# Low-rank factors split flat and carried to their bands through memory, and a first normalization in one VectorE instruction

## The chip, the cores and the metric

The kernel runs on one core of a Trainium2 chip. The metric is the device time of one execution in microseconds (us). Engines are called PE (TensorE), ACT (ScalarE), DVE (VectorE), POOL (GpSimd) and SP (SyncE, which here only issues DMAs). "L919" is line 919 of the kernel before.

## The reference, cut to what matters

Four sublayers are applied to x (1024 tokens of 512 values), each as x + layernorm(f(layernorm(x))). The change touches only the first: a transformer-like block whose seven weight matrices are stored as 4-bit codes with block scales, and every one of whose products has a low-rank addition of rank 16.

```python
def _dequant(codes, scales):
    w = NF4[codes]                              # table of 16 values
    return (w.reshape(O, I // 64, 64) * scales[:, :, None]).reshape(O, I)
def _lin_lora(x, W, A, B):
    return einsum('bsh,oh->bso', x, W) + einsum('bsr,or->bso', einsum('bsh,rh->bsr', x, A), B)
q, k, v = (_lin_lora(x, W, A, B) for W, A, B in ...)
attn = (q + k + v) / 3.0
x1 = x + _lin_lora(attn, ...)                   # o
h = silu(_lin_lora(x1, ...)) * _lin_lora(x1, ...)   # g, u: 512 -> 1792
out = x1 + _lin_lora(h, ...)                    # down: 1792 -> 512
```

The other three sublayers (experts of low rank, attention with 32 heads, a mixture of 8 experts) come later and are not edited.

## The kernel before, in words

**Numbers.** Every matrix operand is split into two float16 halves, high = fp16(v) and low = fp16(v - high), and a product is three matmuls (high*high, high*low, low*high). The high half is made by ACT (`high`, L630), the low half by DVE.

**Weights of the first sublayer.** The weights come as 29 tiles of 128 x 1024 int32 codes: tiles 0 to 7 for q, k, v, o (two each), 14 for g and u, 7 for down. For each tile n: SP loads the codes (`load_codes`, L472) and the scales (`load_scales`); DVE begins the table look-up with two instructions (`warp`, L906 and L908); ACT continues it with six Prelu instructions (`line`, L644); DVE multiplies by the scales (`scaled`, L919); DVE adds the low-rank product that PE made (`add_lora`, L966 to L973, q, k and v being summed first in tiles 0 to 5); ACT makes the high half (`w_high`), DVE the low half (`w_low`, L924). PE's first product with the weights, ("m", 0, 0), waits for `w_low` of tiles 4 and 5.

**The low-rank product.** `lora(n)` on PE (L1300) multiplies two 96-row operands out of L16. L16 has three bands of 32 partitions: for the A factors high, low, high, for the B factors high, high, low, so that one matmul over 96 rows gives all three products. Before, DVE and POOL clear L32 (128 x 9472 float32, L609 and L899), SP then loads each of the 14 factor tensors into three bands (`load_lora`, L494: 24 DMAs of LORA_1, later 18 of LORA_2), ACT converts all 128 rows to float16 (`lora_high`, L651, in two halves of two instructions), and DVE overwrites band 1 of A and band 2 of B with the low halves (`lora_low`, L932, 32 rows, in two halves). SP waits for both clears ahead of LORA_1, which it issues between the second half of x and codes 4.

**The first norm.** For each of 8 token tiles DVE takes the moments (`x_moments`, L938, L940), ACT the root (`x_deviation`, L675), DVE the reciprocal and the product -mean/deviation (`x_norm`, L946 and L948), ACT applies both (`x_normed`, L683), PE transposes the tile (L1268), ACT and DVE split it (`t_high`, L630; `t_low`, L889).

**What sets the order.** Each engine runs its own list in program order and waits on semaphores. The lists are written by a loop over quarter steps qq, four to a pair of weight tiles. In quarter 0 of pair p DVE scales pair p - 1 and adds its low-rank product, in quarters 1 and 2 it warps pair p + 1, in quarter 3 it makes the low halves of pair p - 1; ACT runs three of the twelve `line` instructions of pair p in each quarter and converts pair p - 1 in quarter 2. Before, the other work stands at these steps:

```python
ACT: x_deviation 3, 7   x_normed 5, 9   lora_high 6, 13   t_high 7, 11
DVE: x_moments 2, 6     x_norm 4, 8     lora_low 7, 14    t_low 7, 11
PE:  lora(4), lora(5) at 10, ahead of the transposes of tiles 4 to 7 at 10; "m" from 16
```

From qq = 16 on PE's products are placed by planned costs (PE_US, Q_US); these are not edited. POOL only clears buffers and makes masks, and issues no DMA. SP's list is a fixed order of loads; `load_scales(3)` waits for `scaled` of tile 0 and stands ahead of codes 6 and 7.

Of the kernel before, what the change touches and what calls it, by code (L numbers as in the profile page):

```python
# [16 lines left out]
F16 = mybir.dt.float16  # L17
# [3 lines left out]
ALU = mybir.AluOpType  # L21
# [3 lines left out]
P = 128  # L25
T = 1024
TT = T // P
D = 512
# [6 lines left out]
R = 16  # L35
# [100 lines left out]
def sandwich(nc, I, out):  # L136
    ctx = ExitStack()
    with ctx:
# [40 lines left out]
        OW = [grid(56 * K, KC, D, F16), grid(60 * K, KC, D, F16)]  # L179
        L32 = at(64 * K, LA_N + LB_N)  # L180

# [70 lines left out]
        RS = {k: small(slots[k], 1) for k in norms}  # L252
        NM = small(slots["A", "x"], 1)
        OFF = small(TT, 1)
# [125 lines left out]

        LORA_1 = ("a_q", "a_k", "a_v", "a_o", "b_q", "b_k", "b_v", "b_o")
        LORA_2 = ("a_g", "a_u", "a_down", "b_down", "b_g", "b_u")
        LORA_COLS = (((0, LA["gu"]), (0, LB["gu"])), ((LA["gu"], LA_N), (LB["gu"], LB_N)))
        lora_loads = []
        for name, row, col, n in (("a_q", 0, LA["qk"], D), ("a_k", R, LA["qk"], D), ("a_v", 0, LA["v"], D),
                                  ("a_o", 0, LA["o"], D), ("a_g", 0, LA["gu"], D), ("a_u", R, LA["gu"], D),
                                  ("a_down", 0, LA["down"], INTER), ("b_q", 0, LA_N + LB["qk"], D),
                                  ("b_k", R, LA_N + LB["qk"], D), ("b_v", 0, LA_N + LB["v"], D),
                                  ("b_o", 0, LA_N + LB["o"], D), ("b_down", 0, LA_N + LB["down"], D)):
            lora_loads.append((name, row, lambda p, col=col, n=n: L32[p:p + R, col:col + n]))  # L390
        for g, name in enumerate(("b_g", "b_u")):
            lora_loads.append((name, g * R, lambda p, g=g: L32[p:p + R, LA_N + LB["gu"]:LA_N + LB["down"]]
                               .rearrange("p (c g o) -> p c g o", c=OC // 2, g=2)[:, :, g, :]))


        def duo(p):
# [44 lines left out]


        q_dram = [nc.dram_tensor(f"q_half{i}", (D, T), F16, kind="Internal").ap() for i in range(2)]
        k_dram = [nc.dram_tensor(f"k_half{i}", (HD, T), F16, kind="Internal").ap() for i in range(2)]
# [15 lines left out]
        def _(sp):  # L460
# [28 lines left out]

            def load_lora(names, sem):  # L490
                for g in range(3):
                    for name, row, dst in lora_loads:
                        if name in names:
                            sp.dma_start(dst(32 * g + row), I[name]).then_inc(S(sem), 16)  # L494

            def load_piece(i):
# [25 lines left out]
            load_scales(2)  # L522
            sp.dma_start(IDF, I["ident"]).then_inc(S("ident_in"), 16)
            sp.dma_start(X[:, 4:8, :], I["x"][:, 4:8, :]).then_inc(S("x_in1"), 16)
            sp.wait_ge(S("lora_zero_a"), 1)
            sp.wait_ge(S("lora_zero_b"), 1)
            load_lora(LORA_1, "lora_in0")
            load_codes(4)
# [4 lines left out]
            load_codes(7)  # L533
            load_lora(LORA_2, "lora_in1")
            sp.dma_start(I256, I["ident256"]).then_inc(S("consts"), 16)
# [71 lines left out]
        @block.gpsimd  # L607
        def _(pool):
            nc.gpsimd.memset(L32[:, 0:LA_N], 0.0).then_inc(S("lora_zero_a"), 1)  # L609

            nc.gpsimd.memset(IDB, 0.0).then_inc(S("cst"), 1)
            nc.gpsimd.memset(MASKQ, 0.0).then_inc(S("cst"), 1)
            nc.gpsimd.memset(MASKK, 0.0).then_inc(S("cst"), 1)
            pool.wait_ge(S("cst"), 3)
            nc.gpsimd.affine_select(out=IDB, in_=IDB, compare_op=ALU.not_equal, fill=1.0, base=0,
                                    pattern=[[-1, P]], channel_multiplier=1).then_inc(S("masks"), 1)
            nc.gpsimd.affine_select(out=MASKQ, in_=MASKQ, compare_op=ALU.is_ge, fill=NEG, base=0,
                                    pattern=[[-1, P]], channel_multiplier=1).then_inc(S("masks"), 1)
            nc.gpsimd.affine_select(out=MASKK, in_=MASKK, compare_op=ALU.is_ge, fill=NEG, base=0,
                                    pattern=[[1, P]], channel_multiplier=-1).then_inc(S("masks"), 1)  # L620


        @block.scalar
        def _(act):
# [21 lines left out]

            def lora_high(half):

                act.wait_ge(S(f"lora_in{half}"), 16 * 3 * len((LORA_1, LORA_2)[half]))
                for base, (c0, c1) in zip((0, LA_N), LORA_COLS[half]):  # L650
                    high(L16[:, base + c0:base + c1], L32[:, base + c0:base + c1], 1.0, S("lora_high"))  # L651

# [7 lines left out]
            def w_high(n):  # L660
                ring_lora.wait_read(act, n)
                if n == N_ATTN:
                    act.wait_ge(S("lora_low"), 4)
                if n == N_ATTN + 2 * 3:
                    ring_main.wait_full(act, ("o", KC - 1, HF - 1))
                if n == N_ATTN + 2 * 5:
                    ring_main.wait_full(act, ("u", 1, HF - 1))
                if n == N_ATTN + N_GU:
                    act.wait_ge(S("sum"), 4)
                high(hu_weight(n, 0), WB[n % 8].rearrange("p (k o) -> p k o", k=2), 1.0, S("w_high"))  # L670
# [6 lines left out]

            def x_normed(tt):

                act.wait_ge(S("Ax_norm"), 2 * tt + 2)  # L680
                if tt >= 4:
                    ring_main.wait_full(act, ("T", tt - 4))
                nc.scalar.activation(XN_A[:, tt % 4, :], X[:, tt, :], ACT.Identity, bias=NM[:, tt % 4, :],  # L683
                                     scale=RS["A", "x"][:, tt % 4, :]).then_inc(S("Axn"), 1)

            for qq in range(4 * STEPS_A):
# [4 lines left out]
                if q == 2:  # L691
                    for n in duo(p - 1):
                        if n >= 4:
                            w_high(n)
                for half in range(2):
                    for tt in range(4 * half, 4 * half + 4):
                        if qq == 3 + 4 * half:
                            x_deviation(tt)
                        if qq == 5 + 4 * half:
                            x_normed(tt)  # L700
                        if qq == 7 + 4 * half:
                            t_high("A", tt, ring_main, ("T", tt))
                    if qq == 6 + 7 * half:
                        lora_high(half)
                for _, j, hf in inner_at.get(qq, []):
# [140 lines left out]
        def _(dve):  # L846
# [51 lines left out]

            V.memset(L32[:, LA_N:LA_N + LB_N], 0.0).then_inc(S("lora_zero_b"), 1)  # L899
            V.memset(CUM, 0.0).then_inc(S("cum_zero"), 1)  # L900
# [25 lines left out]

            def lora_low(half):

                dve.wait_ge(S("lora_high"), 2 * half + 2)
                for row, base, (c0, c1) in zip((32, 64), (0, LA_N), LORA_COLS[half]):  # L930
                    v16, v32 = L16[row:row + 32, base + c0:base + c1], L32[row:row + 32, base + c0:base + c1]
                    V.tensor_tensor(v16, v32, v16, ALU.subtract).then_inc(S("lora_low"), 1)  # L932

# [8 lines left out]
            def x_norm(tt):  # L942

                i = tt % 4
                dve.wait_ge(S("Ax_sd"), tt + 1)
                V.reciprocal(RS["A", "x"][:, i, :], SD["A", "x"][:, i, :]).then_inc(S("Ax_norm"), 1)  # L946
                dve.wait_ge(S("Ax_norm"), 2 * tt + 1)
                V.scalar_tensor_tensor(out=NM[:, i, :], in0=MV["A", "x"][:, i, 0:1], scalar=-1.0,  # L948
                                       in1=RS["A", "x"][:, i, :], op0=ALU.mult, op1=ALU.mult).then_inc(S("Ax_norm"), 1)

# [27 lines left out]
            for qq in range(4 * STEPS_A):  # L978
# [14 lines left out]
                for half in range(2):  # L993
                    for tt in range(4 * half, 4 * half + 4):
                        if qq == 2 + 4 * half:
                            x_moments(tt)
                        if qq == 4 + 4 * half:
                            x_norm(tt)
                        if qq == 7 + 4 * half:
                            t_low("A", tt, ring_main, ("T", tt))  # L1000
                    if qq == 7 + 7 * half:
                        lora_low(half)
                for _, j, hf in inner_at.get(qq, []):
# [257 lines left out]
        def _(pe):  # L1261
# [22 lines left out]
            def lora(n):  # L1284

                ring_lora.wait_free(pe, n)
                if n in (4, N_ATTN):
                    pe.wait_ge(S("lora_low"), 2 if n == 4 else 4)
                for i in range(2):
# [414 lines left out]
```

## Time and profile before

| what | us |
|---|---|
| median of 3 runs | 886.19 (885.99 to 889.74) |
| the profiled execution | 890.87 |
| its span, first to last instruction | 888.7 |
| PE busy in the span | 755.5 (85%) |
| DVE busy | 594.4 (67%) |
| ACT busy | 430.7 (48%) |
| DMA, HBM read | 51.34 MB |

The page of the profile cuts the span into 40 slices of 22 us. PE is nearly idle in the first four (digits 0, 1, 3, 2) and at 8 or 9 in most later ones; ACT and DVE are at 5 to 9 in the first twelve; the DMA engines are at 9 in the first two. In the rows below an idle time in square brackets stands before the instruction, with what ended it; "x4" is a run of four instructions with their total; "<-" in a DMA row points from the source to the place it is written to.

### The profile page before, as it was taken

What the parts mean: (1) busy time and instruction counts of PE and PEld (TensorE: products, weight loads), DVE (VectorE), ACT (ScalarE), POOL (GpSimd) and SP (SyncE); (2) the same over time, 40 slices, a digit from 0 to 9 for tenths busy, and PEclk for the clock granted to TensorE, in tenths of its full rate; (3) what the DMA queues carried; (4) which work ended last, traced back from release to release, by engine and by line L of the source; (5) the groups of instructions that cost most, each with busy time, mean ns of one, the idle gap of its engine ahead of it and who ended that gap; (6) DMA issues with size and microseconds to landing.
All of it is one profiled execution on the core that took longest, in us unless ns stands there. A gap on an engine that the chain in (4) does not pass through costs nothing.

```text
span 888.7 us, 10580 instructions
## 1 busy us (share of the span) xinstructions
PE 755.5 (85%) x4094; PEld 352.2 (40%) x4094; DVE 594.4 (67%) x1018; ACT 430.7 (48%) x584; POOL 4.7 (1%) x11
## 2 busy tenths in 40 slices
PE   0132988999999889999868799999978999999996
PEld 0110433444444344544454434433324444444443
DVE  7689957898975447683577676767776645554433
ACT  5989868999994222221110144554652222222222
POOL 2000000000000000000000000000000000000000
PEclk9999989999999989999977899999999999999999
DMA  9942413224430401132502640000250000000000
GB/s 244 171 102 73 140 49 93 72 85 126 109 94 1 160 31 49 49 73 52 96 2 25 124 118 3 2 1 2 80 206 1 1 13 12 13 1 13 13 13 24
DMA packets 25777, 56.35 MB, mean 63 GB/s; under 512 B 4944, under 2 KB 13104, under 8 KB 23552
## 3 DMA queue, kind: packets, MB, share of 16 engines
q1 hardware_dynamic: 25728, 55.68, 24.2%
q8 instruction: 32, 0.52, 0.3%
q14 instruction: 17, 0.14, 0.1%
HBM read 51.34 MB, written 4.33 MB: 63 GB/s over the span
## 4 chain that ended last, share of the span: by engine, by line
PE 72%; DVE 15%; ACT 5%; DMA 3%; issue 3%; SPq 1%; DVEq 0%; ACTq 0%
PE psum L1277 43%; PE psum L1454 7%; PE psum L1417 4%; PE psum L1536 3%; PE psum L1381 3%; DVE arena L1096 3%; DVE arena L889 3%; ACT arena L644 2%; PE psum L1521 2%; DMA arena<-in_codes_attn 2%; PE psum L1268 2%; ACT arena L630 1%; PE psum L1438 1%; PE psum L1418 1%; PE psum L1496 1%
## 5 line engine op out<-in xcount | busy, mean ns | idle before, releaser
L1277 PE MATMUL psum<-arena 128*128 128x512 f16 (+3 forms) x2096 | 416.9, 359 | 27.4 <-DVE arena L889 14.2
L1277 PEld LDWEIGHTS psum<-arena 128*128 128x128 f16 x2096 | 191.5, 99 | 249.8 <-issue 21.4
L644 ACT ACTIVATE arena<-arena 128x1024 f32<-128x1024 f32 x174 | 170.2, 1048 | 8.6 <-DVE arena L908 8.5
L1096 DVE TENSOR_REDUCE arena<-psum 128x1 f32<-128x512 f32 (+3 forms) x176 | 108.5, 639 | 47.9 <-PE psum L1418 46.2
L810 ACT ACTIVATE arena<-psum 128x1024 f32<-128x1024 f32 x80 | 80.6, 1023 | 67.0 <-PE psum L1523 34.0
L1252 DVE TENSOR_TENSOR arena<-arena 128x512 f32<-128x512 f32 x56 | 38.7, 691 | 86.3 <-ACT arena L838 86.0
L630 ACT ACTIVATE arena<-psum 128x512 f16<-128x512 f32 (+1 forms) x74 | 39.3, 559 | 117.3 <-PE psum L1381 53.4
L838 ACT ACTIVATE arena<-psum,arena 128x512 f32<-128x512 f32 x64 | 43.7, 686 | 93.1 <-PE psum L1277 90.2
L889 DVE SCALAR_TENSOR_TENSOR arena<-psum,arena 128x512 f16<-128x512 f32 (+1 forms) x74 | 45.7, 643 | 56.7 <-ACT arena L630 56.6
L1417 PE MATMUL psum<-arena 80*128 80x128 f16 (+3 forms) x256 | 73.3, 326 | 10.0 <-DVE arena L1096 7.9
L630 ACT ACTIVATE arena<-arena 128x512 f16<-128x512 f32 (+5 forms) x68 | 62.3, 952 | 31.3 <-DVE arena L1024 17.2
L1454 PE MATMUL psum<-arena 128*128 128x512 f16 (+1 forms) x340 | 69.7, 356 | 0.0
L1268 PE MATMUL psum<-arena 128*128 128x128 f32 x160 | 27.0, 320 | 43.7 <-ACT arena L683 32.6
L1521 PE MATMUL psum<-arena 80*128 80x512 f16 x160 | 58.5, 386 | 1.0 <-DMA arena<-minus_max 0.6
L627 ACT ACTIVATE arena<-arena 128x1 f32<-128x1 f32 x56 | 11.4, 203 | 93.7 <-DVE arena L854 93.7
L1418 PE MATMUL psum<-arena 128*128 128x128 bf16 x256 | 54.2, 236 | 0.0
L1454 PEld LDWEIGHTS psum<-arena 128*128 128x128 f16 x340 | 31.2, 100 | 30.7 <-issue 2.2
L1536 PE MATMUL psum<-arena 128*32 128x512 f32 x320 | 42.6, 604 | 0.7 <-DVE arena L1162 0.4
L906 DVE SCALAR_TENSOR_TENSOR arena<-arena 128x1024 f32<-128x1024 int32 x29 | 35.3, 1217 | 10.8 <-DMA arena<-in_codes_attn 10.8
L1268 PEld LDWEIGHTS psum<-arena 128*128 128x128 f32 x160 | 22.7, 167 | 49.0 <-issue 32.0
L1417 PEld LDWEIGHTS psum<-arena 80*128 80x128 f16 x256 | 26.5, 104 | 39.3 <-DVE arena L1096 28.3
L1300 PE MATMUL psum<-arena 96*128 96x512 f16 x54 | 16.6, 434 | 27.1 <-DVE arena L932 14.0
(97 smaller groups left out, 649.3 us busy)
## 6 DMA issues: line engine op xcount, KB each, us to landing
arena<-in_w_e SPq DMA_DIRECT2D x8, 1024.0 KB, 4.9
arena<-in_codes_gu SPq DMA_DIRECT2D x14, 512.0 KB, 6.8
arena<-in_codes_attn SPq DMA_DIRECT2D x8, 512.0 KB, 13.7
arena<-in_x SPq DMA_DIRECT2D x4, 1024.0 KB, 8.6
arena<-q_half SPq DMA_DIRECT2D x32, 128.0 KB, 4.4
arena<-in_scales_gu SPq DMA_DIRECT2D x14, 256.0 KB
arena<-in_codes_down SPq DMA_DIRECT2D x7, 512.0 KB, 6.9
arena<-in_scales_down SPq DMA_DIRECT2D x14, 256.0 KB
```

The costliest lines, as they stand in the source:

```text
L630: nc.scalar.activation(dst, src, ACT.Copy, scale=scale).then_inc(sig, 1)
L644: nc.scalar.activation(WB[n % 8], WB[n % 8], ACT.Prelu, bias=bias, scale=scale, alpha=slope).then_inc(S("line"), 1)
L810: nc.scalar.activation(PT4[:, u % 2, 2 * half:2 * half + 2, :], ring_sc.at(key), ACT.Exp).then_inc(ring_sc.free(key), 1)
L889: V.scalar_tensor_tensor(out=dst, in0=src, scalar=scale, in1=hi, op0=ALU.mult, op1=ALU.subtract).then_inc(sig, 1)
L1096: V.tensor_reduce(MX[:, tt, h:h + g], ring_max.at(key)[:, 0:g * w].rearrange("p (g w) -> p g w", g=g), AX_X, ALU.max).then_inc(ring_max.fr ...
L1268: ins = nc.tensor.transpose(ring.at(key)[:, P * k:P * k + P], src[:, P * k:P * k + P], IDF)
L1277: ins = mm(dst, l, r, start=(i == 0), stop=(i == len(pairs) - 1))
L1417: mm(dst, QX[0:QROWS, h + i, P * tt:P * tt + P], KX[0:QROWS, 512 * b:512 * b + w], start=True, stop=True)
L1418: ins = mm(dst[:, w - P:w], IDB, MASKQ, start=False, stop=True, skip_group_check=True)
L1454: ins = mm(*parts[i], start=(i == 0), stop=(i == len(parts) - 1), skip_group_check=True)
L1521: ins = mm(dst, KX[0:QROWS, keys], QX[0:QROWS, h:h + 4, tile], start=True, stop=not ends_here)
L1536: ins = mm(ring_pv.at(key)[32 * g:32 * g + 32, :], V1[:, 4 * (tt // 4) + j, :], PT4[:, u % 2, g, :], start=(j == 0), stop=ends(u), skip_gr ...
```

## The change

L32 becomes a flat 128 x 2368 tile that one DMA fills from one tensor put together ahead of the launch: the 32 x 9472 array of both factors, with its zeros, read as 128 rows. ACT makes its high half in one instruction at qq = 2 and DVE its low half in one at qq = 3. POOL writes both halves to two DRAM tensors and reads them back as six DMAs into the three bands of L16. PE waits for these six ahead of `lora(4)`. The clears of L32, the 42 factor loads, and the waits on them go. The first norm is applied by DVE with one `tensor_scalar` for each tile (subtract the mean, multiply by the reciprocal), behind the reciprocal at qq = 4 and 8; L948 and ACT's L683 go.

```diff
-        L32 = at(64 * K, LA_N + LB_N)
+        L_FLAT = (LA_N + LB_N) // 4
+        L32 = at(64 * K, L_FLAT)
+        LF = [at(76 * K + 6 * K * i, L_FLAT, F16) for i in range(2)]
...
+        lora_dram = [nc.dram_tensor(f"lora_half{i}", (32, LA_N + LB_N), F16, kind="Internal").ap() for i in range(2)]
...
             sp.dma_start(IDF, I["ident"]).then_inc(S("ident_in"), 16)
+            sp.dma_start(L32, I["lora"]).then_inc(S("lora_in"), 16)
             sp.dma_start(X[:, 4:8, :], I["x"][:, 4:8, :]).then_inc(S("x_in1"), 16)
-            sp.wait_ge(S("lora_zero_a"), 1)
-            sp.wait_ge(S("lora_zero_b"), 1)
-            load_lora(LORA_1, "lora_in0")
             load_codes(4)
             load_codes(5)
             load_scales(3)
             load_codes(6)
             load_scales(4)
             load_codes(7)
-            load_lora(LORA_2, "lora_in1")
...
         def _(pool):
-            nc.gpsimd.memset(L32[:, 0:LA_N], 0.0).then_inc(S("lora_zero_a"), 1)
...
+            for half in range(2):
+                pool.wait_ge(S(("lora_high", "lora_low")[half]), 1)
+                pool.dma_start(lora_dram[half].rearrange("r (q c) -> (r q) c", q=4), LF[half]).then_inc(S(f"lora_out{half}"), 16)
+            for half in range(2):
+                pool.wait_ge(S(f"lora_out{half}"), 16)
+                for c0, c1, bands in ((0, LA_N, ((0, 2), (1,))[half]), (LA_N, LA_N + LB_N, ((0, 1), (2,))[half])):
+                    for g in bands:
+                        pool.dma_start(L16[32 * g:32 * g + 32, c0:c1], lora_dram[half][:, c0:c1]).then_inc(S("lora_in16"), 16)
...
-            def lora_high(half):
-                act.wait_ge(S(f"lora_in{half}"), 16 * 3 * len((LORA_1, LORA_2)[half]))
-                for base, (c0, c1) in zip((0, LA_N), LORA_COLS[half]):
-                    high(L16[:, base + c0:base + c1], L32[:, base + c0:base + c1], 1.0, S("lora_high"))
+            def lora_high():
+                act.wait_ge(S("lora_in"), 16)
+                high(LF[0], L32, 1.0, S("lora_high"))
...
-                if n == N_ATTN:
-                    act.wait_ge(S("lora_low"), 4)
...
+                if qq == 2:
+                    lora_high()
...
-                        if qq == 5 + 4 * half:
-                            x_normed(tt)
...
-                    if qq == 6 + 7 * half:
-                        lora_high(half)
...
-            V.memset(L32[:, LA_N:LA_N + LB_N], 0.0).then_inc(S("lora_zero_b"), 1)
...
+            def lora_low():
+                dve.wait_ge(S("lora_high"), 1)
+                V.tensor_tensor(LF[1], L32, LF[0], ALU.subtract).then_inc(S("lora_low"), 1)
...
-                V.scalar_tensor_tensor(out=NM[:, i, :], in0=MV["A", "x"][:, i, 0:1], scalar=-1.0,
-                                       in1=RS["A", "x"][:, i, :], op0=ALU.mult, op1=ALU.mult).then_inc(S("Ax_norm"), 1)
+                dve.wait_ge(S("Ax_norm"), tt + 1)
+                if tt >= 4:
+                    ring_main.wait_full(dve, ("T", tt - 4))
+                V.tensor_scalar(XN_A[:, i, :], X[:, tt, :], MV["A", "x"][:, i, 0:1], RS["A", "x"][:, i, :],
+                                ALU.subtract, ALU.mult).then_inc(S("Axn"), 1)
...
-                    if qq == 7 + 7 * half:
-                        lora_low(half)
+                    if qq == 3 and not half:
+                        lora_low()
...
-                if n in (4, N_ATTN):
-                    pe.wait_ge(S("lora_low"), 2 if n == 4 else 4)
+                if n == 4:
+                    pe.wait_ge(S("lora_in16"), 16 * 6)
```

## Rows read from the trace of the kernel before

**Rows 1.** Busy time by stretch: us, busy (instructions) of PE, PEld, DVE, ACT, POOL, PEclk, DMA share, GB/s.
```profile
23.40:85.80 62.40, 12.98 (x44) 7.85 (x44) 50.88 (x64) 58.22 (x70) 0.00 (x0) 1.00 0.57 116
85.90:147.00 61.10, 52.70 (x220) 22.54 (x220) 49.40 (x51) 49.82 (x61) 0.00 (x0) 0.94 0.32 90
147.00:300.00 153.00, 152.92 (x701) 69.02 (x702) 118.49 (x127) 127.28 (x158) 0.00 (x0) 0.99 0.28 77
```

**Rows 2.** Waits of PE, first 180 us: total, times, longest.
```profile
PE psum L1277 <- DVE arena L924: 13.2, 1, 13.2
```

**Rows 3.** Timeline of DVE, first 90 us: start, us, instruction, idle time before it.
```profile
17.79 1.23 DVE L906 SCALAR_TENSOR_TENSOR arena<-arena 128x1024 f32<-128x1024 int32 x1 [0.20 <-DMA arena<-in_codes_attn]
...
20.20 0.69 DVE L938 BATCH_NORM_STATS2 arena<-arena 128x6 f32<-128x512 f32 x1
...
23.40 2.35 DVE L919 SCALAR_TENSOR_TENSOR arena<-arena 128x1024 f32<-128x1024 f32 x2
25.66 0.16 DVE L946 RECIPROCAL arena<-arena 128x1 f32<-128x1 f32 x1
...
26.65 0.16 DVE L948 SCALAR_TENSOR_TENSOR arena<-arena 128x1 f32<-128x1 f32 x1
31.68 1.23 DVE L906 SCALAR_TENSOR_TENSOR arena<-arena 128x1024 f32<-128x1024 int32 x1 [4.86 <-DMA arena<-in_codes_attn]
...
36.37 1.23 DVE L906 SCALAR_TENSOR_TENSOR arena<-arena 128x1024 f32<-128x1024 int32 x1 [2.21 <-DMA arena<-in_codes_attn]
...
44.46 3.53 DVE L932 TENSOR_TENSOR arena<-arena 32x1536 f16<-32x1536 f32 x2
...
62.07 2.48 DVE L889 SCALAR_TENSOR_TENSOR arena<-psum,arena 128x512 f16<-128x512 f32 x4 [3.56 <-ACT arena L630]
...
76.43 7.00 DVE L932 TENSOR_TENSOR arena<-arena 32x2304 f16<-32x2304 f32 x2
83.46 2.36 DVE L924 TENSOR_TENSOR arena<-arena 128x1024 f16<-128x1024 f32 x2
```

**Rows 4.** Timeline of ACT, first 92 us, in the same form.
```profile
22.10 1.28 ACT L675 ACT_TABLE_LOAD   x1
...
23.79 5.77 ACT L644 ACTIVATE arena<-arena 128x1024 f32<-128x1024 f32 x6
29.46 2.92 ACT L683 ACTIVATE arena<-arena 128x512 f32<-128x512 f32 x4
...
40.71 2.02 ACT L630 ACTIVATE arena<-psum 128x512 f16<-128x512 f32 x4
```

**Rows 5.** Groups by shape, first 90 us: busy us, mean ns of one, idle before.
```profile
L630 ACT ACTIVATE arena<-arena 128x2304 f16<-128x2304 f32 x1 | 2.1, 2121 | 0.0
```

**Rows 6.** Line 884: ns of one (min/median/max), first and last start.
```profile
L884 DVE TENSOR_SCALAR arena<-arena x24: 545/546/547, 322.6 to 818.2; 128x512 f32<-128x512 f32 x24
```

**Rows 7.** Timeline of SP's DMA issues, first 30 us: first and last of 24.
```profile
6.82 0.34 SPq L494 DMA_DIRECT2D arena<-in_a_q  x1
...
17.44 0.43 SPq L494 DMA_DIRECT2D arena<-in_b_o  x1
```

**Rows 8.** DMA issued at 5.77 us: KB, us to landing.
```profile
arena<-in_x SPq DMA_DIRECT2D x1, 1024.0 KB, 19.1
```

**Rows 9.** Two stretches of the front, columns as in rows 1.
```profile
12.00:15.00 3.00, 0.00 (x0) 0.00 (x0) 0.00 (x0) 3.00 (x4) 0.00 (x0) 1.00 1.03 343
15.00:24.90 9.90, 0.00 (x0) 0.00 (x0) 9.38 (x14) 9.87 (x15) 0.00 (x0) 1.00 1.07 209
```

**Rows 10.** DMAs through DRAM between 340 and 600 us: KB each, median us to landing.
```profile
arena<-q_half SPq DMA_DIRECT2D x32, 128.0 KB, 4.4
q_half<-arena SPq DMA_DIRECT2D x16, 128.0 KB, 1.8
```

**Rows 11.** Timeline of PE, first 60 us.
```profile
48.05 3.59 PE L1300 MATMUL psum<-arena 96*128 96x512 f16 x8 [13.99 <-DVE arena L932]
...
53.82 3.67 PE L1268 MATMUL psum<-arena 128*128 128x128 f32 x16 [2.18 <-ACT arena L683]
```

More of the change, by code:

```diff
@@ L252, in sandwich @@
         RS = {k: small(slots[k], 1) for k in norms}
-        NM = small(slots["A", "x"], 1)
         OFF = small(TT, 1)
@@ L379, in stage @@
             return STAGE_FIRST[i], S("stage_f0" if i == 0 else "stage_f"), 1 if i == 0 else N_FIRST - 1, None
[L381 to L393, printed above, removed]
         def duo(p):
@@ L488, in load_scales @@
                 sp.dma_start(s2[:, 0:512], broadcast(src, 16)).then_inc(S(f"scales{n % 3}"), 16)
[L490 to L494, printed above, removed]
             def load_piece(i):
@@ L676, in x_deviation @@
                                      bias=EPS).then_inc(S("Ax_sd"), 1)
[L678 to L684, printed above, removed]
             for qq in range(4 * STEPS_A):
@@ L925, in w_low @@
                                 ALU.subtract).then_inc(S("w_low"), 1)
[L927 to L932, printed above, removed]
+            def lora_low():
+                dve.wait_ge(S("lora_high"), 1)
+                V.tensor_tensor(LF[1], L32, LF[0], ALU.subtract).then_inc(S("lora_low"), 1)
             def x_moments(tt):
@@ L946, in x_norm @@
                 V.reciprocal(RS["A", "x"][:, i, :], SD["A", "x"][:, i, :]).then_inc(S("Ax_norm"), 1)
-                dve.wait_ge(S("Ax_norm"), 2 * tt + 1)
-                V.scalar_tensor_tensor(out=NM[:, i, :], in0=MV["A", "x"][:, i, 0:1], scalar=-1.0,
-                                       in1=RS["A", "x"][:, i, :], op0=ALU.mult, op1=ALU.mult).then_inc(S("Ax_norm"), 1)
+                dve.wait_ge(S("Ax_norm"), tt + 1)
[3 more added lines that the diff above has]
+                                ALU.subtract, ALU.mult).then_inc(S("Axn"), 1)
             def piece_low(i):
@@ L1648 @@
     bgu = a["L0_attn_lora_B_gu"].reshape(2, OC // 2, 256, R)
+    lora = np.zeros((32, LA_N + LB_N), np.float32)
+    for row, col, v in ((0, LA["qk"], A[0][:, perm]), (R, LA["qk"], A[1][:, perm]), (0, LA["v"], A[2][:, perm]),
+                        (0, LA["o"], A[3][:, perm]), (0, LA["gu"], A[4][:, perm]), (R, LA["gu"], A[5][:, perm]),
+                        (0, LA["down"], a["L0_attn_lora_A_down"]), (0, LA_N + LB["qk"], B[0][perm].T),
+                        (R, LA_N + LB["qk"], B[1][perm].T), (0, LA_N + LB["v"], B[2][perm].T),
+                        (0, LA_N + LB["o"], B[3][perm].T), (0, LA_N + LB["down"], a["L0_attn_lora_B_down"][perm].T)):
+        lora[row:row + R, col:col + v.shape[1]] = v
+    for g in range(2):
+        of = lora[g * R:g * R + R, LA_N + LB["gu"]:LA_N + LB["down"]].reshape(R, OC // 2, 2, 256)
+        of[:, :, g, :] = bgu[g].transpose(2, 0, 1)
+        lora[g * R:g * R + R, LA_N + LB["gu"]:LA_N + LB["down"]] = of.reshape(R, -1)
     pos = np.arange(512, dtype=np.float64)
@@ L1673 @@
         "scales_down": a["L0_attn_scales_down"][perm].T,
-        "a_q": A[0][:, perm], "a_k": A[1][:, perm], "a_v": A[2][:, perm], "a_o": A[3][:, perm],
-        "a_g": A[4][:, perm], "a_u": A[5][:, perm], "a_down": a["L0_attn_lora_A_down"],
-        "b_q": B[0][perm].T, "b_k": B[1][perm].T, "b_v": B[2][perm].T, "b_o": B[3][perm].T,
-        "b_g": bgu[0].transpose(2, 0, 1), "b_u": bgu[1].transpose(2, 0, 1),
-        "b_down": a["L0_attn_lora_B_down"][perm].T,
+        "lora": lora.reshape(P, -1),
         "w_base": rows(a["L0_ffn_W_base"][perm].T), "b_base": bias_rows(a["L0_ffn_b_base"][perm]),
```

## The prediction

> **What bounds the kernel now.** I began with the busy time by stretch [rows 1]. From 147 us to 300 us PE is busy 152.92 of 153.00 us: nothing that ACT or DVE do there can bring the end nearer. From 85.9 to 147 it is busy 52.70 of 61.10. Ahead of that it does almost nothing (12.98 of 62.40 us), while ACT is busy 58.22 and DVE 50.88. So the question is when PE can start for good. The waits of PE answer it: its longest late wait, 13.2 us, is ended by L924, the low half of weight tiles 4 and 5 [rows 2]; the first "m" product starts near 85.9, when that pair of instructions ends [rows 3]. From there on ACT and DVE wait for PE and PE for them in a fixed order of work, so I take everything behind 85.9 to move as one block.
>
> Hence I follow DVE's queue from 23.40 (first `scaled`) to 85.9. It stands still three times in it: 4.86 and 2.21 us for codes 4 and 5, and 3.56 us for ACT's `t_high` [rows 3]. And it does two things that are not weights: `lora_low`, 3.53 and 7.00 us [rows 3].
>
> **The change, part by part.**
>
> *Loads on SP.* The 24 factor loads ahead of codes 4 are issued from 6.82 to 17.87 us, one every 0.46 us [rows 7]; codes 4 and 5 stand behind them. With one load in their place, codes 4 and 5 are issued near 7 us instead of 18. DVE will want codes 4 near 32.0 us and codes 5 near 34.4 (below), and they landed at 31.6 and 36.4 with 11 us more of queue. What moves ahead of codes 5 from 15 us on is the rest of the flat load, x and two code tiles, at most 3.3 MB: 9.6 us at the 343 GB/s of the large loads, 15.8 us at the 209 GB/s of the stretch with the factor loads [rows 9], so 31 us at the worst. Both waits go: 7.07 us. The 18 later loads only delay constants wanted after 100 us: nothing.
>
> *The flat split.* ACT's half has 2368 columns; 2304 take 2.12 us [rows 5], so 2.18. DVE's: 6400 columns take 7.00 us [rows 3], so 2.59. `lora_low` now stands ahead of the first `scaled`, which therefore waits for two things: DVE's own queue, whose moments end at 23.40 [rows 3], so 23.40 + 2.59 = 26.0; and the flat load, landing at L, so L + 2.18 + 2.59 = L + 4.8. L counts only beyond 21.2. The nearest row is the second half of x, issued at the same place: 1.05 MB, landing at 5.77 + 19.1 = 24.9 [rows 8]. Upper end: that, plus 0.16 MB more, 25.4. But 15.0 to 24.9 ran at 209 GB/s with the factor loads in it, after 343 [rows 9]; those 2.07 MB at 343 take 6.0 us, so 21.0 + 0.5 = 21.5. I take L = 22.0, near the lower figure because the factor loads are gone. First `scaled` at 26.8: 3.4 us later than now. (Bounds: 30.2 with L = 25.4; 24.4 if codes 3, for which DVE waits 0.20 us [rows 3], and so the moments, come 1.6 us earlier.) The 4.75 us clear that DVE does first delays nothing that is still late at 17.79, when codes 3 decide: nothing.
>
> *`lora_low` at its old places:* 3.53 + 7.00 = 10.53 us off DVE.
>
> *The norm.* Now four tiles cost DVE 1.1 us (25.66 to 26.8 [rows 3]). Then each is a reciprocal with its wait (0.19) and a `tensor_scalar` of 128x512, 0.55 [rows 6]: 0.74, four 2.96. Plus 1.9 for each group of four, 3.8 in all. ACT loses 2.92 us for each group [rows 4].
>
> Of such a move the Trainium skill ("Perfetto Trace Analysis", section "Optimizing Scalar/DVE Operations") says that where VectorE is saturated, work that either engine can do may be better on ScalarE. By that the norm would stay on ACT and the sum would be 3.8 us lower. The rows don't bear it out: ACT is the fuller one, 58.22 of 62.40 us against 50.88 [rows 1], and 2.92 us more ahead of its `t_high` would go into the wait that comes next.
>
> *ACT's `t_high`.* After the flat half ACT has three `line`s (0.96 us each [rows 4]), the table load with the four roots (22.10 to 23.79 [rows 4]), twelve `line`s (11.5) and the first `t_high` (0.5 [rows 4]): L + 18.7. DVE comes to `t_low` after `scaled` (2.26), norms (2.96), two warps (2.41 each: 17.79 to 20.20 [rows 3]) and moments (3.20 [rows 3]): L + 4.8 + 13.2 = L + 18.0. A new wait of 0.7 us. At the second `t_low` ACT has four `t_high` (2.0), four roots (0.4), twelve `line`s (11.5) and one `t_high` more: L + 32.6. DVE has `t_low` (2.48), `scaled` and as many sums (4.5), norms (2.96) and warps (4.8): L + 33.5. So the 3.56 us wait goes; ACT would have it back if it were 0.9 us slower.
>
> *POOL's bounce.* PE's queue has `lora(4)` and `lora(5)` ahead of the transposes of x tiles 4 to 7, so the new wait holds those back too, and through them `t_high`, `t_low` and everything behind on ACT and DVE. Harmless until when: the last transpose must be done by L + 34.9 (when ACT needs it for DVE's fourth `t_low`); before it go four tiles' transposes, 3.67 us, and eight low-rank matmuls, 3.59 us [rows 11]. So all six loads must land by L + 27.6, 49.6 us. The trace before has no DMA from POOL. Lower end: the later queries, which go through DRAM too, 128 KB in 1.8 us out and 4.4 us back [rows 10]; with 0.61 MB out and 1.82 MB back at 343 GB/s, 3.2 and 9.3 us. The low half is ready at L + 4.8; plus 0.5 to issue, 3.2 out, six issues at SP's 0.46 us (2.8), 9.3 back: L + 20.6. Upper end: 19.1 us a leg, as x in the crowded front [rows 8]: L + 46.3. I take the lower, since the crowd is gone by then (x and codes 4, 5 have landed, only codes 6, 7 and two scales are under way). Hidden, with 7 us to spare.
>
> **The sum.** Off: 4.86 + 2.21 + 3.56 + 3.53 + 7.00 = 21.2. On: 3.8 + 0.7 + 3.4 = 7.9. PE starts 13.3 us earlier, at 72.6. The profiled execution (890.87, of which 888.7 is span) becomes 877.6. It stands 4.7 us above the median of 886.19; I carry the microseconds over: **872.9 us**.
>
> **Rivals.**
>
> *The bounce is late, and the kernel slower.* Place: PE's wait at `lora(4)`. Price: one for one beyond L + 27.6. It eats the gain when the last load lands at L + 40.9, that is with legs of 16.4 us; at the upper end, L + 46.3, it costs 18.7 - 13.3 = 5.4 us: 891.6. For it: the queue is new, the two legs and the six issues stand in series, and the front's landings are long. Against it: the short legs of rows 10. The Trainium skill ("SBUF — State Buffer", section "Who interferes with whom") adds that GpSimd cannot write the descriptors of its DMAs while VectorE runs certain instructions in a double-rate mode, `tensor_scalar` among them, which is what the norm becomes. The `tensor_scalar` here needs 546 ns for 512 columns [rows 6], no faster per column than the plain subtraction (1.09 ns [rows 3]), which is no sign of a double rate; four of them in a row would hold POOL for 2.2 us, less than the 7 to spare. Slower: 5 in 100; late by part of it, still faster: 8.
>
> *The flat load is late.* L = 25.4 gives 3.4 us more: 876.3; this is the end of my main case. It would take L = 31 to leave only half a per cent. Beyond the main case: 5 in 100.
>
> *The gain is given back.* Between 85.9 and 147 PE still idles 8.4 us [rows 1]; if these gaps hung on something that the front doesn't move (a load's date, not the order of ACT and DVE), they would widen by the 13.3 us and the time stay 886. Against it: DMAs are at a third of their time there [rows 1], and the weight loads wait on `scaled`, which moves too. With "the flat tile saves nothing because DVE finds another wait", 7 in 100.
>
> **How the numbers follow.** Main case 72 in 100: with the bounds of 24.4 and 30.2 for the first `scaled`, 870.5 to 876.3. Better than that (a shorter DVE queue, PE's first products less slow): 3. Partly late bounce or flat load: 13, from 876.3 to 882. No change: 7. Slower: 5. The range from 868.5 to 881.5 leaves out some 15 in 100. Half a per cent, about what a measurement of this kernel can tell from no change, is 4.4 us: faster than 881.8 with 0.88, within it 0.07, slower 0.05.
>
> **What would show it.** In the profile after: the first weight matmul of PE near 72.6 us, still released by the low half of tiles 4 and 5; codes 4 and 5 ending no wait of DVE; first `scaled` near 26.8; PE's wait at `lora(4)` ending well ahead of the transposes of tile 4; DVE's busy share ahead of PE's start near 100%. After it the same gaps as now and a span shorter by as much as PE's start is earlier. Wrong would be: `lora(4)` released by a DMA after 50 us; ACT standing at the flat load beyond 25 us; or PE's start early and the gaps up to 147 us wider.

## The result and the profile after

The changed kernel takes 875.28 us (median of 4 runs, 875.02 to 876.13) against 886.09 for the kernel before in the same comparison; the ratio is 0.9852, 95% interval 0.9822 to 0.9882. A second comparison, on another occasion, gave 875.56 against 889.16: 0.9857 (0.9833 to 0.9881). The forecast was 872.9 with a range from 868.5 to 881.5. The profiled execution took 875.49 us, with a span of 873.3.

The first thing to read is PE's timeline, since the prediction stands on when PE starts. The first line is of the kernel before, the others of the changed kernel.

```profile
85.88 12.51 PE L1277 MATMUL psum<-arena 128*128 128x512 f16 x48 [13.17 <-DVE arena L924]
...
46.22 3.59 PE L1271 MATMUL psum<-arena 96*128 96x512 f16 x8 [13.12 <-DMA arena<-lora_half]
49.60 2.51 PE L1239 MATMUL psum<-arena 128*128 128x128 f32 x16
...
71.21 12.24 PE L1248 MATMUL psum<-arena 128*128 128x512 f16 x48 [6.02 <-DVE arena L895]
```

The first weight matmul starts at 71.21 us, 14.7 earlier than before, and is still released by the low half of tiles 4 and 5 (now L895). The low-rank matmuls ahead of it (L1271) are now released by the bounce, and the transposes follow them at once. DVE's timeline, the lines that answer to [rows 3]:

```profile
14.66 1.23 DVE L877 SCALAR_TENSOR_TENSOR arena<-arena 128x1024 f32<-128x1024 int32 x1 [4.93 <-DMA arena<-in_codes_attn]
...
23.76 2.63 DVE L901 TENSOR_TENSOR arena<-arena 128x2368 f16<-128x2368 f32 x1 [1.02 <-ACT arena L615]
26.30 2.35 DVE L890 SCALAR_TENSOR_TENSOR arena<-arena 128x1024 f32<-128x1024 f32 x2
28.57 0.15 DVE L915 RECIPROCAL arena<-arena 128x1 f32<-128x1 f32 x1
28.76 0.55 DVE L919 TENSOR_SCALAR arena<-arena 128x512 f32<-128x512 f32 x1
...
31.18 1.22 DVE L877 SCALAR_TENSOR_TENSOR arena<-arena 128x1024 f32<-128x1024 int32 x1
...
40.23 2.48 DVE L861 SCALAR_TENSOR_TENSOR arena<-psum,arena 128x512 f16<-128x512 f32 x4 [0.97 <-ACT arena L615]
...
54.58 2.47 DVE L861 SCALAR_TENSOR_TENSOR arena<-psum,arena 128x512 f16<-128x512 f32 x4
...
68.80 2.35 DVE L895 TENSOR_TENSOR arena<-arena 128x1024 f16<-128x1024 f32 x2
```

From 26.30 on DVE stands still once, 0.97 us for `t_high`; the 4.86, 2.21 and 3.56 us of before are gone, and so are both `lora_low` at their old places. ACT's timeline shows the new wait, 4.11 us for the flat load, and behind it twelve `line`s in one piece:

```profile
9.77 7.68 ACT L629 ACTIVATE arena<-arena 128x1024 f32<-128x1024 f32 x8 [1.34 <-DVE arena L879]
21.55 2.18 ACT L615 ACTIVATE arena<-arena 128x2368 f16<-128x2368 f32 x1 [4.11 <-DMA arena<-in_lora]
...
28.27 11.45 ACT L629 ACTIVATE arena<-arena 128x1024 f32<-128x1024 f32 x12
```

POOL's timeline has the bounce, two writes out and six loads back, and the DMA view of 24 to 45 us their landings (KB each, median us to landing):

```profile
24.04 0.69 POOL L600 DMA_DIRECT2D lora_half<-arena  x1 [21.80 <-ACT arena L615]
26.69 0.54 POOL L600 DMA_DIRECT2D lora_half<-arena  x1 [1.97 <-DVE arena L901]
28.25 3.60 POOL L605 DMA_DIRECT2D arena<-lora_half  x6 [1.02 <-DMA lora_half<-arena]
```

```profile
lora_half<-arena POOLq DMA_DIRECT2D x2, 592.0 KB, 3.6
arena<-lora_half POOLq DMA_DIRECT2D x3, 352.0 KB, 12.1
arena<-lora_half POOLq DMA_DIRECT2D x3, 240.0 KB, 9.5
```

Last, the busy time by stretch, cut where [rows 1] are cut but by the new times (23.4 to PE's start, to the stretch that PE fills, and in it):

```profile
23.40:71.20 47.80, 11.61 (x44) 7.07 (x44) 45.76 (x60) 47.77 (x62) 4.83 (x8) 0.68 0.67 175
71.20:132.00 60.80, 52.32 (x220) 22.51 (x221) 49.49 (x51) 50.87 (x62) 0.00 (x0) 0.91 0.32 90
132.00:288.00 156.00, 153.57 (x703) 68.99 (x704) 119.75 (x129) 128.99 (x160) 0.00 (x0) 0.99 0.28 78
```

Ahead of PE's start ACT is now busy 47.77 of 47.80 us and DVE 45.76. PE's granted clock there is 0.68, where the kernel before had 1.00 [rows 1]; the eight low-rank matmuls take 3.59 us in both [rows 11], and PE's start waits for DVE anyway, so no cost of it is seen in the front. Behind it the stretch with the gaps is as before: PE idles 8.5 us in 60.8, against 8.4 in 61.1. Nothing was given back there.

### The profile page after: what moved, and what is told of

Read it like the earlier page. It is cut to its first block, busy times and chain, and to the rows that moved or that the text cites. A ratio compares the mean times of both kernels' runs of the same rounds, so it can differ in the third digit from the quotient of the medians.

```text
span 873.3 us, 10528 instructions
## 1 busy us (share of the span) xinstructions
PE 753.9 (86%) x4094; PEld 351.5 (40%) x4094; DVE 584.3 (67%) x1014; ACT 418.6 (48%) x573; POOL 6.3 (1%) x18
## 4 chain that ended last, share of the span: by engine, by line
PE 73%; DVE 14%; ACT 6%; DMA 3%; issue 3%; SPq 1%; DVEq 0%; ACTq 0%
PE psum L1248 44%; PE psum L1425 7%; PE psum L1388 4%; ACT arena L629 4%; PE psum L1507 3%; PE psum L1352 3%; DVE arena L1067 3%; DVE arena L861 3%; PE psum L1492 2%; PE psum L1239 2%; DMA arena<-in_lora 2%; ACT arena L615 2%; PE psum L1409 2%; PE psum L1389 1%; PE psum L1467 1%
## 5 line engine op out<-in xcount | busy, mean ns | idle before, releaser
L615 ACT ACTIVATE arena<-arena 128x512 f16<-128x512 f32 (+5 forms) x65 | 56.0, 897 | 35.1 <-DVE arena L995 17.2
L1425 PE MATMUL psum<-arena 128*128 128x512 f16 (+1 forms) x340 | 69.7, 356 | 0.0
L995 DVE SCALAR_TENSOR_TENSOR arena<-psum,arena 128x512 f32<-128x512 f32 x28 | 19.2, 687 | 29.9 <-PE psum L1248 17.9
```

The source lines that it names most:

```text
L615: nc.scalar.activation(dst, src, ACT.Copy, scale=scale).then_inc(sig, 1)
L1425: ins = mm(*parts[i], start=(i == 0), stop=(i == len(parts) - 1), skip_group_check=True)
```

## The experiments

All runs, with PE's first weight matmul as it was forecast and as the trace has it. A median stands beside that of the kernel before on the same chip in the same comparison.

| kernel | PE starts, forecast | measured | median us | before | ratio (95%) |
|---|---|---|---|---|---|
| before, again | 81.4 or 85.9 | 85.6 | 888.47 | 889.08 | 0.9987 (0.9972 to 1.0003) |
| norm alone | 83.9 | 83.5 | 886.47 | 889.08 | 0.9960 (0.9937 to 0.9984) |
| flat tile alone | 76.4 | 76.8 | 879.19 | 889.08 | 0.9876 (0.9858 to 0.9894) |
| codes first | 85.1 | 85.8 | 889.59 | 889.08 | 1.0006 (0.9989 to 1.0023) |
| change, again | none stated | 71.2 | 875.56 | 889.16 | 0.9857 (0.9833 to 0.9881) |
| late bounce | 1:1 beyond 49.1 | 85.4 | 889.65 | 888.78 | 1.0015 (0.9988 to 1.0042) |
| flat load late | 75.6 | 75.8 | 880.13 | 888.78 | 0.9881 (0.9838 to 0.9925) |
| split later | 69.2 to 69.7 | 69.0 | 873.75 | 889.16 | 0.9832 (0.9809 to 0.9855) |
| and low-rank products behind | 69.2 | 69.5 | 870.98 | 889.16 | 0.9799 (0.9774 to 0.9825) |
| and moments first | 67.1 | 67.0 | 871.37 | 889.16 | 0.9807 (0.9783 to 0.9830) |

**The kernel before, again** (no edit). The medians moved by 10.8 us in the first comparison and PE's start by 14.7; was the front or something later different?

> The kernel before, unchanged, to see where its executions differ: the profiled one took 890.87 us, the median is 886.09, and against the profiled one the change moved the first weight matmul of PE by 14.7 us and the whole span by 15.4, where the medians differ by 10.8. Theory A (the front is what varies): in an execution near 886 the first weight matmul of PE comes some 4.5 us earlier than 85.9, near 81.4, and the gain of 10.8 is the gain of the front. Theory B (a later stage varies): the first weight matmul is at 85.9 within 1 us here too, and the 4.5 us lie behind it.

PE starts at 85.6. The profiled execution was a long one (890.13), so this alone doesn't decide between the theories; the kernel of the fourth experiment does, whose work behind PE's start is the same: its profiled execution took 885.19, with PE's start at 85.8. So theory B: the difference lies behind. Ten executions of the kernel before took 885.64 to 891.01 us. Where the difference arises is looked for by cutting the two traces at the same distance from PE's start. The long execution:

```profile
505.60:525.60 20.00, 19.02 (x127) 7.96 (x125) 14.05 (x22) 8.82 (x10) 0.00 (x0) 0.83 0.74 173
655.60:685.60 30.00, 22.05 (x115) 10.09 (x115) 18.71 (x32) 7.61 (x13) 0.00 (x0) 0.89 0.19 71
```

and the short one:

```profile
505.80:525.80 20.00, 18.43 (x108) 7.21 (x107) 15.20 (x25) 10.74 (x12) 0.00 (x0) 1.00 0.69 152
655.80:685.80 30.00, 22.85 (x118) 11.27 (x119) 19.73 (x39) 5.67 (x11) 0.00 (x0) 0.94 0.09 36
```

The column after POOL's is PE's granted clock. The stretch 420 to 440 us behind PE's start, in the attention sublayer, runs at the full 2.4 GHz in the short one (1.00) and for about a third of the time at 1.2 GHz in the long one (0.83). From PE's start to the end of the span the short one takes 797.2 us (85.8 to 883.0), the long one 802.4 (85.6 to 888.0). Followed instruction by instruction on DVE, the long one falls behind by 0.9 us up to 363 us behind PE's start, by 1.1 more up to 402, by 2.0 more in the stretch from 420 to 430, and by 1.2 more near 580, where the second pair of lines has 0.89 against 0.94. So the stretch with the largest difference of the clock holds 2 of the 5 us, and the piece before 402 is not explained. The changed kernel's profiled execution has 0.83 there too, and 802.1 us behind PE's start:

```profile
491.20:511.20 20.00, 18.91 (x116) 7.59 (x113) 14.24 (x23) 8.88 (x11) 0.00 (x0) 0.83 0.74 171
```

In the twelve profiled executions of this record, the two with 1.00 in this stretch take 797.2 and 798.6 us behind PE's start, the ten with 0.83 to 0.87 take 801.1 to 803.2. The kernel before came out in the first comparison mostly at 886 and in the later ones mostly at 889, while nine runs of the changed kernel lie between 874.8 and 877.2. None of these nine is a short one, against 13 of 52 of the kernel before (below 886.5); whether the change has a part in that, the runs don't show. Like against like, the change is worth the 14 to 15 us of its front: the two profiled spans differ by 15.4. What decides the clock in that stretch, the runs don't show.

**The norm alone.** The kernel before with `x_norm` as the change has it, `x_normed` and L948 gone.

```diff
+                V.tensor_scalar(XN_A[:, i, :], X[:, tt, :], MV["A", "x"][:, i, 0:1], RS["A", "x"][:, i, :],
+                                ALU.subtract, ALU.mult).then_inc(S("Axn"), 1)
...
-                            x_normed(tt)
```

> The kernel before with the norm alone moved to DVE. My replay of the two queues: DVE pays 1.6 us for four tiles, ACT loses 2.9; the first group hides in DVE's wait for codes 4, at the second ACT's early t_high takes away DVE's wait of 3.56 us. PE's first weight matmul 2.0 us earlier, time 2 us below the kernel before. Rival, the Trainium skill's rule that a saturated VectorE should not be given work that ScalarE can do: DVE's 3.2 us are paid in full, time 3 us above the kernel before.

PE's start is 83.46, 2.2 to 2.4 earlier than in the two traces of before, and the time 2.6 us shorter. The replay (both queues followed through with the edit in) holds; that DVE would pay for the norm in full, the rival, does not.

```profile
83.46 13.12 PE L1268 MATMUL psum<-arena 128*128 128x512 f16 x48 [13.16 <-DVE arena L913]
```

**The flat tile alone.** The changed kernel with the norm put back: L948 and `x_normed` as before.

> The changed kernel with the norm back on ACT (two small DVE instructions and ACT's scale and bias). My replay: t_high of the first four tiles 2.9 us later, of the last four 5.2 us later than in the changed kernel, DVE waits for both; PE's first weight matmul near 76.4 instead of 71.2, time near 880.5. Rival, the Trainium skill's rule for a saturated VectorE: DVE's queue is 3 us shorter, PE starts near 68, time near 872.

PE starts at 76.84, 5.6 us later than with the norm on DVE, and the time is 879.19. Of the 5.6 us, 0.7 are not the norm's: in this execution the flat load landed that much later (ACT takes it up at 22.22 against 21.55), and DVE's first `scaled` follows it (26.97 against 26.30). The norm is worth 5.0, where 5.2 was forecast. DVE's timeline has both waits that the replay named, 5.34 and 3.60 us for ACT's `t_high` (before the second the first has already shifted everything):

```profile
43.72 2.48 DVE L872 SCALAR_TENSOR_TENSOR arena<-psum,arena 128x512 f16<-128x512 f32 x4 [5.34 <-ACT arena L616]
...
60.20 2.48 DVE L872 SCALAR_TENSOR_TENSOR arena<-psum,arena 128x512 f16<-128x512 f32 x4 [3.60 <-ACT arena L616]
```

**Codes first.** The kernel before, with two issues moved:

```diff
+            load_codes(4)
+            load_codes(5)
             sp.wait_ge(S("lora_zero_a"), 1)
             sp.wait_ge(S("lora_zero_b"), 1)
             load_lora(LORA_1, "lora_in0")
-            load_codes(4)
-            load_codes(5)
```

> The kernel before with codes 4 and 5 issued ahead of the first 24 factor loads, nothing else. The sum of the prediction counted DVE's two waits for codes, 7.07 us, as 7.07 us of time; if waits add up like that, this alone gains about 7 us, 879. My replay of ACT's queue says otherwise: ACT runs without a break from 11.6 to 48.8 us, so DVE, freed from the codes, waits for t_high instead; PE's first weight matmul comes 0.8 us earlier, time 885.3.

Nothing is gained. DVE's two waits for codes are gone and stand again, 7.52 us in one piece, at `t_low`; on ACT the factors, now issued later, cost 0.44 us, more than half of the 0.8 that the replay gave.

```profile
41.86 2.48 DVE L889 SCALAR_TENSOR_TENSOR arena<-psum,arena 128x512 f16<-128x512 f32 x4 [7.52 <-ACT arena L630]
```

```profile
35.65 2.85 ACT L630 ACTIVATE arena<-arena 128x1536 f16<-128x1536 f32 x2 [0.44 <-DMA arena<-in_b_o]
```

**The change, again.** The text on record:

> The changed kernel again, beside the kernel before on the same chip. The kernel before was 886.1 in four runs of the first comparison and 889.1 in twenty of the second, with the same front, so its own spread of some 5 us lies behind PE's start. My theory: the change moves everything behind PE's start by 14 to 15 us and the late spread is independent of it, so over many runs the difference is nearer 14 than 10.8: ratio near 0.984. Rival: the late stage takes back 4 us of it always: ratio near 0.988.

13.6 us between the medians, ratio 0.9857; PE starts at 71.23. The ratio lies between the two forecasts, and its interval (0.9833 to 0.9881) holds both, so this comparison doesn't decide between them; the kernel before had short executions among its nine (885.03 the shortest).

**A late bounce.** POOL's loads wait until DVE has scaled four tiles.

```diff
                 pool.wait_ge(S(f"lora_out{half}"), 16)
+                pool.wait_ge(S("scaled"), 4)
```

> The changed kernel, but POOL issues the six loads into the bands only after DVE has scaled tiles 2 and 3 (45.0 us) instead of at 28.3. Theory of the prediction: a late bounce costs nothing until PE's first low-rank matmul would start after 49.1 us (it started at 46.2), and one for one beyond. Six issues take 3.6 us, the loads 4.4 to 12 us more: the last lands between 53 and 61, so PE's first weight matmul comes 4 to 12 us later than 71.2, by as much as the first low-rank matmul starts behind 49.1; time 880 to 887. Rival: PE's order does not matter, the products are wanted only by add_lora at 59.2: nothing lost up to there, PE's start within 2 us of 71.2.

```profile
63.06 3.60 PE L1272 MATMUL psum<-arena 96*128 96x512 f16 x8 [30.54 <-DMA arena<-lora_half]
66.44 3.42 PE L1240 MATMUL psum<-arena 128*128 128x128 f32 x16
...
85.38 12.80 PE L1249 MATMUL psum<-arena 128*128 128x512 f16 x48 [6.02 <-DVE arena L896]
```

The landing was forecast too early (53 to 61), since the last load took 15.2 us where at most 12 were allowed; so PE's start and the time lie outside their forecasts. The rule that was to be tested holds at this one point: the low-rank matmuls start at 63.06, 14.0 us beyond 49.1; PE's start should be 71.2 + 14.0 = 85.2 and is 85.38. The whole gain is gone (889.65 against 888.78). On ACT the wait stands in front of `t_high`, on PE's transposes, as the rival of the prediction had it:

```profile
67.54 0.60 ACT L616 ACTIVATE arena<-psum 128x512 f16<-128x512 f32 x1 [14.37 <-PE psum L1240]
```

**The flat load late.** The load of L32 behind codes 4 and 5.

```diff
-            sp.dma_start(L32, I["lora"]).then_inc(S("lora_in"), 16)
             sp.dma_start(X[:, 4:8, :], I["x"][:, 4:8, :]).then_inc(S("x_in1"), 16)
             load_codes(4)
             load_codes(5)
+            sp.dma_start(L32, I["lora"]).then_inc(S("lora_in"), 16)
```

> The changed kernel with the flat load issued behind the second half of x and codes 4 and 5 instead of ahead of them. It lands about when codes 5 did, near 26 us instead of 21.5, and codes 4 and 5 earlier. Theory: its landing counts one for one, DVE's first scaling at L + 4.8, PE's first weight matmul at L + 49.6, so near 75.6, time 4.4 us above the changed kernel. Rival: ACT and DVE catch up by the codes that now come early, PE's start within 1 us of 71.2.

```profile
26.18 2.18 ACT L615 ACTIVATE arena<-arena 128x2368 f16<-128x2368 f32 x1 [8.63 <-DMA arena<-in_lora]
```

ACT's half starts at 26.18, 4.63 us later than in the changed kernel, and PE at 75.84, 4.63 us later. One for one.

**Three steps further.** The changed kernel leaves three waits in its front: ACT's 4.11 us for the flat load, DVE's 4.93 us for codes 2, and a bounce with little to spare. The first step:

```diff
-                if qq == 2:
+                if qq == 3:
                     lora_high()
...
                         scaled(n)
+                    if p == 1:
+                        lora_low()
...
-                    if qq == 3 and not half:
-                        lora_low()
```

> The changed kernel with ACT's flat half after the last line of the first pair (a step later) and DVE's flat half behind the first scaling. ACT no longer stands 4.1 us at the flat load ahead of its lines, DVE begins to scale at 22.7 instead of 26.3 and does the flat half behind it: my replay gives t_low at 38.2 instead of 40.2 and PE's first weight matmul at 69.2 instead of 71.2. The bounce starts 1.3 us later and is wanted 2 us earlier, and had 2.9 us to spare: it may cost some 0.5 us. PE's start at 69.2 to 69.7, time 1.5 to 2 us below the changed kernel. Rival (the bounce has real slack or none): 69.2, or 71 and no gain.

```profile
21.57 2.18 ACT L615 ACTIVATE arena<-arena 128x2368 f16<-128x2368 f32 x1 [1.39 <-DMA arena<-in_lora]
...
50.96 2.06 ACT L615 ACTIVATE arena<-psum 128x512 f16<-128x512 f32 x4 [0.41 <-PE psum L1239]
```

PE starts at 69.03. ACT's wait for the load falls to 1.39 us. The bounce (low-rank matmuls at 46.48) is now late by 0.41 us for ACT, which DVE does not feel. The second step moves `lora(4)` and `lora(5)` behind the transposes in PE's list:

> The same, and PE's two low-rank products of tiles 4 and 5 stand behind the transposes of x tiles 4 to 7 instead of ahead of them, so that a late bounce holds back nothing until add_lora of tile 4, some 12 us later. PE's first weight matmul at 69.2, time 2.0 us below the changed kernel. If e5 is at the same place, the bounce was not late there.

PE starts at 69.46, which is later by the 0.42 us by which codes 2 landed later here (DVE takes them up at 15.08 against 14.66): the bounce had cost nothing in the step before. The time came out 4.6 us below the changed kernel where 2.0 was forecast, and 2.8 below the step before. PE's start does not explain these 2.8 us; this profiled execution has a granted clock of 1.00 in the stretch 420 to 440 us behind PE's start, where the step before has 0.86. The third step puts the moments ahead of the warp of tile 2, and the flat half behind the roots and the norm:

```diff
-                        if qq == 2 + 4 * half:
+                        if qq == 6 * half:
                             x_moments(tt)
...
```

> The same, and DVE's moments of the first four x tiles go ahead of the warp of tile 2, into its wait of 4.9 us for codes 2; ACT takes the roots ahead of the flat half and DVE the norm ahead of its flat half. My replay: first scaling near 20, t_low at 36.1, PE's first weight matmul near 67.1, time 4 us below the changed kernel. Rival: x arrives late and pushes the warps of tiles 2 and 3, nothing gained over e6.

```profile
14.93 1.22 DVE L877 SCALAR_TENSOR_TENSOR arena<-arena 128x1024 f32<-128x1024 int32 x1 [1.96 <-DMA arena<-in_codes_attn]
...
36.05 2.48 DVE L861 SCALAR_TENSOR_TENSOR arena<-psum,arena 128x512 f16<-128x512 f32 x4 [0.82 <-ACT arena L615]
```

PE starts at 67.04 as forecast, `t_low` at 36.05 (36.1), and the time is 4.2 us below the changed kernel, as forecast (4). But it is no shorter than the second step's: 871.37 against 870.98. Behind PE's start this profiled execution takes 803.2 us, the one of the second step 798.6, and the stretch 420 to 440 us behind it is at 0.83 again. The second and third steps both beat the changed kernel, by 4.6 and 4.2 us between medians; which of them is better, these runs can't tell.

## Why the prediction was right, and where it was off

**Reading the bound.** That L924 (the low half of tiles 4 and 5) releases PE held in every trace: wherever one value of PE's start was forecast, or a late bounce counted one for one, it was met within 0.7 us. That PE's start sets the time held to within the 6 us by which the rest differs (last paragraph).

**The first `scaled`:** 26.8 forecast, 26.30 measured. The flat load landed at 21.5 (22.0 taken from a bound between 21.2 and 25.4), the two halves took 2.18 and 2.63 us (2.18 and 2.59). That its landing counts one for one was shown by the late flat load.

**The norm:** four tiles take 2.61 us (28.57 to 31.18), not 2.96: the next reciprocal starts under the end of the `tensor_scalar`, so the sum of durations was 0.35 us too long for each group, 0.7 in all. **ACT's `t_high`:** 0.97 us of wait, 0.7 forecast; no second wait, as forecast. Together with the 0.5 us of `scaled` these give 0.9 of the 1.4 us by which PE starts earlier than the 72.6 of the sum; the other half microsecond was not traced to a place.

**The rule for a saturated VectorE.** The Trainium skill ("Perfetto Trace Analysis", section "Optimizing Scalar/DVE Operations") says that work may be better placed on ScalarE where VectorE is saturated. Taken for this stretch, that would have left the norm on ACT; but DVE was busy 50.88 of 62.40 us [rows 1] and not saturated, and the measurement decides for the move: on top of the flat tile it is worth 5.0 us of PE's start, alone 2.2 to 2.4. The engine that a piece of work leaves was the fuller one, and DVE's waits were waits for it.

**The sum was right, its terms were not separate gains.** The prediction listed 4.86 + 2.21 us for the codes as a saving by the shorter SP list. Alone that saving is worth nothing (codes first). The flat tile alone moves PE's start by 8.8 us (85.6 to 76.8), the norm alone by 2.2, and both by 14.4: 3.4 us more than their sum, or 2.7 with the flat load landing as early in the one as in the other. The total came out because it was made by following both queues with all edits in, not by adding up the edits.

**The bounce** was the term most mis-sized: all six loads by L + 20.6 forecast, PE released at 46.22 = L + 24.7 (L is the flat load's landing, 21.55). The second write took 3.3 us (3.2 forecast); the six loads took 7.5 to 14.8 us each, and the last, issued at 31.36, took the 14.8, where 9.3 were allowed:

```profile
L605 POOL DMA_DIRECT2D arena<-lora_half x6: 492/662/664, 28.2 to 31.4; - x6
...
DMA to landing us min/median/max: 7.5/11.4/14.8
```

So 2.9 us were to spare and not 7. That the bounce stayed hidden all the same was in part luck: loads some 3 us longer would have shown. The late bounce showed at one point, 14 us beyond this margin, that each microsecond costs one, up to the whole gain: the rival that ends slower had the right mechanism and price. The other rival named with it was that `tensor_scalar` on DVE holds up POOL's issues. The first line above gives the shortest, median and longest issue in ns: the four issues that begin together with a `tensor_scalar` of the norm (28.74 to 30.71) take 0.66 us each, the first and the last 0.50 and 0.49. With the norm on ACT (the flat tile alone) all six take 0.49 to 0.50:

```profile
L606 POOL DMA_DIRECT2D arena<-lora_half x6: 492/492/504, 28.9 to 31.5; - x6
```

So the norm does slow the issues, by 0.17 us each and 0.7 in all, where the prediction estimated up to 2.2 and saw no sign of it. The Trainium skill ("SBUF — State Buffer", section "Who interferes with whom") has GpSimd starved of its descriptors while VectorE runs in a double-rate mode. The trace agrees that VectorE delays the issues, though the 546 ns gave no sign of such a mode, and it shows no issue held for a whole `tensor_scalar` of 0.55 us.

**The block behind PE's start.** "Everything behind 85.9 moves as one block" was the step that failed, though by less than the range. In the order of work it held: the stretch that PE fills begins at 132.0 against 147.1, 15.1 us earlier. In its duration it doesn't hold to better than some 6 us (797.2 to 803.2 between traces with the same work), and at least 2 of these arise where the clock granted 420 to 440 us behind PE's start differs from execution to execution. I carried a profiled execution's gain over to a median without asking how the 4.7 us between the two came about; 13.3 us in the sum then met 14.7 at PE's start, 10.8 between the medians of one comparison and 13.6 in the next. That 872.9 and 875.28 lie so near each other is therefore in part luck.

## What to carry to other kernels

When two engines feed a third in a fixed order, price a change by replaying both queues with every edit in, from the first common wait to the release of the third engine; an idle gap that is removed on one engine can stand again, whole, at the next place where it meets the other, as the 7.07 us for the codes did, and edits worth 2 and 9 us alone can be worth 14 together. Look for what is queued behind a new wait on its own engine: the bounce was wanted by an operation 13 us later, but it held back four transposes, and its margin was 2.9 us. Correct a trace for what landed later in that execution before its numbers are set against another's. And before a difference of half a per cent is read from medians, profile the same kernel more than once, cut by distance from a common event.

## What the runs showed of the hardware that was not expected

Executions with the same work behind PE's start fall up to 6 us apart there (797.2 to 803.2 us), far from anything edited; 2 of the 5 us between two of them arise in one stretch of 10 us in which TensorE's granted clock differs (0.83 against 1.00 over 20 us). What decides the clock there stays open. VectorE's `tensor_scalar` makes a DMA issue on GpSimd that begins with it last 0.66 us instead of 0.49. And with the six loads into the bands, 32 partitions each, little is moved though the DMA engines are full: in the late bounce, with two code tiles and two scale loads beside them, the stretch 48 to 60 us ran at a DMA share near 1.0 and these rates (columns as in [rows 1]), where the large loads of the front reach 343 GB/s [rows 9]. The last of the code tiles, of 128 partitions, took 16.2 us from its issue at 45.53 in the same crowd. Whether the 32 partitions, the size of the packets or POOL's queue makes this slow, no run here separates.

```profile
48.00:52.00 4.00, 0.00 (x0) 0.00 (x0) 3.89 (x8) 4.00 (x5) 0.46 (x1) 0.50 1.03 265
52.00:56.00 4.00, 0.00 (x0) 0.00 (x0) 2.42 (x3) 1.17 (x2) 0.00 (x0) 0.50 1.05 198
56.00:60.00 4.00, 0.00 (x0) 0.00 (x0) 0.00 (x0) 0.00 (x0) 0.00 (x0) 0.50 0.98 183
```
